# First gate and up product of the last stage, issued inside the last step of the attention ahead of it

### What does this kernel compute?

```python
def _L1_ffn_ref(x, w_gate, w_up, w_down):           # 704 x 256, 704 x 256, 256 x 704
    def fp4_quant_dequant(x):                       # blocks of 16 along the last axis
        xb = x.reshape(shape[:-1] + (shape[-1] // 16, 16))
        scale = jnp.maximum(jnp.max(jnp.abs(xb), axis=-1, keepdims=True) / 6.0, 1e-12)
        q = _GRID[jnp.searchsorted(_MID, jnp.abs(xb / scale))] * jnp.sign(xb) * scale
    gate = fp4_linear(x, w_gate)                    # both sides rounded to the grid first
    y = fp4_linear(x, w_up)
    return fp4_linear(jax.nn.silu(gate) * y, w_down)
...
x = x + _L1_xattn_ref(_layernorm(x), ctx_1024, ctx_1024, mask, ...)    # stage c, 16 heads
x = x + _L1_ffn_ref(_layernorm(x), w_gate, w_up, w_down)               # stage d
```

### Which lines change?

The operands of the first gate and up product (`xqT`, `ps_g`, `ps_x`) are allocated once for both stages, in place of the attention's own `qT`, `ps_s` and `ps_x`. The first tile's turn, split, gate and up product and silu, the second tile's turn, and the rounding and rescaling of step -3 move from stage d's first steps into stage c's last two steps. The helpers `turned_x`, `high_x`, `low_x`, `gate_up` and `silu` are the former inner functions of stage d, moved and unchanged in what they issue.

```diff
+        xqT = [place(held_c, "xqT_" + n, [P, DC, P], FP32R) for n in ("high", "low")]
+        ps_g, ps_x = bank(held_c, "ps_g", -(-2 * F // BANK)), bank(held_c, "ps_x")
...
+        def gate_up(pe, t):
+            pe.wait_ge(xT_low, t + 1)
+            if later(t):
+                pe.wait_ge(h_done, t)
+            for a in (BANK, 0, 2 * BANK):
+                z = min(a + BANK, 2 * F)
+                for c in range(DC):
+                    mm = split_product(nc, ps_g[:, a:z].rearrange("p (r n) -> p r n", n=P), [x[:, c, :] for x in xqT],
+                                       [w[:, a // P:z // P, c * P:(c + 1) * P] for w in wff], c == 0, c == DC - 1)
+                if a == 0:
+                    mm.then_inc(gate_done, 1)
+            mm.then_inc(gu_done, 1)
...
 # stage c, gpsimd, at the end
                         divided(pool, -2, 0)
-                        for k in (UNITS - 1, UNITS):
-                            low_weights(k)
+                        low_weights(UNITS - 1)
+                        rescaled(pool, -3, 1)
+                        low_weights(UNITS)
...
 # stage c, tensor, step t
                                 out_product(t - 2)
+                            if is_tile(t, T):
+                                turned_x(pe, 0, 0)
                             if is_tile(t, T + 1):
                                 turn_weights(UNITS)
+                                pe.wait_ge(masked, NG * T)
+                                gate_up(pe, 0)
+                                turned_x(pe, 1, 1)
...
 # stage c, scalar, step t
                                 out_transposes(t - 2)
+                            if is_tile(t, T + 1):
+                                high_x(act, 0)
...
                                 high_weights(UNITS)
+                                act.wait_ge(o_done, T)
+                                silu(act, 0)
...
 # stage c, vector, step t
                                 low_out(t - 2)
+                            if is_tile(t, T + 1):
+                                low_x(dve, 0)
...
                                 residual(t - 2)
+                            if is_tile(t, T + 1):
+                                rounded(dve, -3, 1)
...
 # stage d, vector, step i
-                        if has(i - 2):
+                        if has(i - 2) and not is_tile(i, -1):
                             rounded(dve, i - 2, u, ps_b)
...
-                        if valid(i + 1):
-                            low_x(i + 1)
+                        if valid(i + 1) and not is_tile(i, -1):
+                            low_x(dve, i + 1)
...
 # stage d, gpsimd, step i
-                        if has(i - 2):
+                        if has(i - 2) and not is_tile(i, -1):
                             rescaled(pool, i - 2, u)
...
 # stage d, tensor, step i
-                        if valid(i):
-                            gate_up(i)
-                        if valid(i + 1):
-                            transposes(i + 1, 1 - u)
+                        if valid(i) and not is_tile(i, 0):
+                            gate_up(pe, i)
+                        if valid(i + 1) and not (is_tile(i, -1) or is_tile(i, 0)):
+                            turned_x(pe, i + 1, 1 - u)
...
 # stage d, scalar, step i
-                        if valid(i):
-                            gate_up(i)
-                        if valid(i + 1):
-                            front(i + 1)
+                        if valid(i) and not is_tile(i, 0):
+                            silu(act, i)
+                        if valid(i + 1) and not is_tile(i, -1):
+                            high_x(act, i + 1)
```

More of the change, by code:

```diff
@@ L1264, in build @@
         rstd_done = folds["d"][2]
+        xqT = [place(held_c, "xqT_" + n, [P, DC, P], FP32R) for n in ("high", "low")]
+        ps_g, ps_x = bank(held_c, "ps_g", -(-2 * F // BANK)), bank(held_c, "ps_x")
+        gate, upper = ps_g[:, 0:F], ps_g[:, F:2 * F]
+        sg = work[:, 0:F]
         twice_done, near_done, gate_done = sem("d_twice_done"), sem("q_near_done"), sem("d_gate_done")
@@ L1388, in repeated, with turned_x, high_x, low_x @@
             nc.scalar.activation(qout[u][:, 0:HALF], qout[u][:, HALF:P], ACT.Copy).then_inc(twice_done, 1)
+        def turned_x(pe, t, u):
+            pe.wait_ge(q_done, count(t - AHEAD))
+            if later(t):
+                pe.wait_ge(xT_low, t)
+            for c in range(DC):
+                mm = nc.tensor.transpose(ps_x[:, c * P:(c + 1) * P], qout[u][:, (FC + c) * P:(FC + c + 1) * P], ident[:])
+            mm.then_inc(xT_done, 1)
+        def high_x(act, t):
+            act.wait_ge(xT_done, t + 1)
+            if later(t):
+                act.wait_ge(gu_done, t)
+            nc.scalar.activation(xqT[0][:], ps_x[:, 0:D].rearrange("p (c n) -> p c n", c=DC), ACT.Copy).then_inc(xT_out, 1)
+        def low_x(dve, t):
+            dve.wait_ge(xT_out, t + 1)
+            if later(t):
+                dve.wait_ge(gu_done, t)
+            nc.vector.tensor_tensor(xqT[1][:], ps_x[:, 0:D].rearrange("p (c n) -> p c n", c=DC), xqT[0][:],
+                                    ALU.subtract).then_inc(xT_low, 1)
+        def gate_up(pe, t):
+            pe.wait_ge(xT_low, t + 1)
+            if later(t):
+                pe.wait_ge(h_done, t)
+            for a in (BANK, 0, 2 * BANK):
+                z = min(a + BANK, 2 * F)
+                for c in range(DC):
+                    mm = split_product(nc, ps_g[:, a:z].rearrange("p (r n) -> p r n", n=P), [x[:, c, :] for x in xqT],
[3 more added lines that the diff above has]
+            mm.then_inc(gu_done, 1)
+        def silu(act, t):
+            act.wait_ge(gate_done, t + 1)
+            if later(t):
+                act.wait_ge(h_done, t)
+            nc.scalar.activation(sg, gate, ACT.Silu).then_inc(silu_done, 1)
         def attention_c():
@@ L1393, in attention_c @@
                 pT, xnT = (work[:, a:a + n * P].rearrange("p (c n) -> p c n", n=P) for a, n in ((0, KC), (KC * P, DC)))
-                qT, onT = ([place(tmp, f"c_{m}T_" + n, [P, DC, P], FP32R) for n in ("high", "low")] for m in ("q", "on"))
+                qT, onT = xqT, [place(tmp, "c_onT_" + n, [P, DC, P], FP32R) for n in ("high", "low")]
                 mn, rs = (place(tmp, "c_" + n, [P, H]) for n in ("mn", "rs"))
                 on = work[:, (KC + DC) * P:(KC + DC) * P + D]
-                ps_s = bank(tmp, "c_ps_s", 3)
+                ps_s = ps_g
                 ps_p = [bank(tmp, f"c_ps_p{n}") for n in range(2)]
-                ps_x = bank(tmp, "c_ps_x")
                 ps_o = bank(tmp, "c_ps_o")
@@ L1863, in build @@
         with ExitStack() as tmp:
-            xqT = [place(tmp, "xqT_" + n, [P, DC, P], FP32R) for n in ("high", "low")]
             hqT = [[place(tmp, f"hqT{u}_" + n, [P, FC, P], FP32R) for n in ("high", "low")] for u in range(2)]
-            sg = work[:, 0:F]
-            ps_g = bank(tmp, "d_ps_g", -(-2 * F // BANK))
-            ps_x = bank(tmp, "d_ps_x")
             ps_h = bank(tmp, "d_ps_h", 2)
@@ L1871, in build @@
             ps_b = bank(tmp, "d_ps_b")
-            gate, upper = ps_g[:, 0:F], ps_g[:, F:2 * F]
             FIRST, LO, HI, LAST = -1, BEHIND + 1, T - BEHIND - 1, T + BEHIND
@@ L1890, in _ @@
                 def _(dve):
[L1891 to L1896, removed]
                     def low_h(t, u):
@@ L1952, in _ @@
                 def _(pe):
[L1953 to L1972, removed]
                     def hidden(t, u):
@@ L2014, in _ @@
                 def _(act):
[L2015 to L2026, removed]
                     def hidden(t, u):
```

### What does the profiler show before the change?

One profiled execution on the slowest core, in us unless ns is written; L12 is line 12 of the kernel. 1 busy time (PEld: TensorE's weight loads), 2 busy tenths in 40 slices (PEclk: granted clock), 3 DMA queues, 4 the chain that ended last, 5 costly groups with the idle time before them and its releaser, 6 DMA issues. The chain is left out here.

```text
span 945.7 us, 19314 instructions
## 1 busy us (share of the span) xinstructions
PE 891.4 (94%) x6022; PEld 824.7 (87%) x6022; DVE 737.4 (78%) x1668; ACT 563.2 (60%) x1921; POOL 422.0 (45%) x353
## 2 busy tenths in 40 slices
PE   7989999999999979978999999999977999999996
PEld 5889899999999968866899999999966888888896
DVE  3768787778677752586898888888858999999996
ACT  3677788788788864521555555655544555455442
POOL 3343354434223356311454655555634545545542
PEclk9989999999999998998999999999959999999999
DMA  9400100100000012100000000000000000000001
GB/s 287 143 1 2 28 1 2 28 1 2 23 1 2 1 35 108 12 3 1 1 0 0 0 0 0 0 0 1 1 3 1 12 22 17 17 22 17 17 24 34
DMA packets 28427, 20.58 MB, mean 22 GB/s; under 512 B 15005, under 2 KB 27214, under 8 KB 28238
## 3 DMA queue, kind: packets, MB, share of 16 engines
q1 hardware_dynamic: 28366, 19.83, 7.0%
HBM read 15.24 MB, written 4.19 MB: 21 GB/s over the span
## 5 line engine op out<-in xcount | busy, mean ns | idle before, releaser
L608 ACT ACTIVATE sx<-sx,mn 128x77 f32<-128x77 f32 x512 | 176.5, 354 | 15.3 <-DVE mn L727 15.3
L419 POOL TENSOR_TENSOR sx<-sx,rs 128x1232 f32<-128x1232 f32 x32 | 72.0, 2251 | 116.9 <-DVE rs L734 116.9
L608 ACT ACTIVATION_READ_ACCUMULATOR sx<-sx,mn 128x1 f32 x512 | 99.5, 194 | 0.0
L1660 ACT ACTIVATE c_sx<-c_sx,factor 128x1232 f32<-128x1232 f32 x32 | 42.4, 1326 | 89.5 <-POOL c_sx L1463 89.5
L1381 POOL TENSOR_TENSOR q_out<-q_grid,q_scale 128x960 f32<-128x960 f32 (+2 forms) x37 | 59.5, 1607 | 80.0 <-DVE q_grid L1368 80.0
L127 PE MATMUL d_ps_g<-wff_high,xqT_high 128*128 128x512 f32 (+1 forms) x192 | 76.1, 396 | 8.9 <-DVE xqT_low L1895 8.7
L535 PE MATMUL a_ps_y<-VO_high,pT_high 128*128 128x256 f32 x320 | 81.4, 294 | 0.4 <-ACT pT_high L598 0.4
L1334 POOL TENSOR_TENSOR q_v<-q_in,q_inv 128x960 f32<-128x960 f32 (+2 forms) x37 | 59.4, 1605 | 46.4 <-DVE q_inv L1327 46.4
L1463 POOL TENSOR_TENSOR c_sx<-c_sx,c_mn 128x1232 f32<-128x1232 f32 x32 | 72.0, 2250 | 14.0 <-DVE c_mn L1753 14.0
L1569 PE MATMUL c_ps_o<-VB,work 128*128 (+4 forms) x640 | 77.0, 278 | 0.6 <-DVE c_onT_low L1735 0.6
L1569 PEld LDWEIGHTS c_ps_o<-VB,work 128*128 128x128 f32 (+1 forms) x640 | 76.2, 197 | 1.3 <-issue 0.9
(11 more groups left out here) (235 smaller groups left out, 2721.8 us busy)
## 6 DMA issues: line engine op xcount, KB each, us to landing
X<-in_x SPq DMA_DIRECT2D x4, 1024.0 KB, 9.2
out<-X SPq DMA_DIRECT2D x32, 128.0 KB, 1.7
wnat<-in_ffn SPq DMA_DIRECT2D x1, 2112.0 KB, 11.1
mask<-in_mask_a SPq DMA_DIRECT2D x4, 308.0 KB, 5.8
mask<-in_mask_c SPq DMA_DIRECT2D x4, 308.0 KB, 6.9
X<-in_L_WkT SPq DMA_DIRECT2D x2, 512.0 KB, 5.2
X<-in_L_WvT SPq DMA_DIRECT2D x2, 512.0 KB, 9.9
work<-in_L_Wq SPq DMA_DIRECT2D x1, 1024.0 KB, 9.4
```

What stands on the lines that cost most here:

```text
L419: nc.gpsimd.tensor_tensor(by_head(sx[:, t % 2, :]), by_head(sx[:, t % 2, :]), rs[:].unsqueeze(2).to_broadcast([P, H, NK]), ALU.mult).then_ ...
L608: op = nc.scalar.activation(s, s, ACT.Exp, bias=mn[:, k:k + 1], scale=-1.0, accum_out=sm[:, k:k + 1])
```

### How long did it take before?

| | us |
|---|---|
| median of 3 runs (lowest, highest) | 943.31 (943.04, 947.01) |
| profiled execution's own time | 947.54 |
| its span | 945.7 |
| TensorE busy in the span | 891.4 (94%) |
| VectorE busy | 737.4 (78%) |
| ScalarE busy | 563.2 (60%) |
| GpSimd busy | 422.0 (45%) |
| mean granted TensorE clock | 0.971 of full |

### Did it help?

Run time went up by 0.51%.

The changed kernel takes 949.88 us (median of 10 runs, 945.55 to 951.97) against 945.14 us (10 runs, 941.52 to 948.39) of the kernel before: ratio 1.0051, 95% interval 1.0032 to 1.0069. By that ratio it is slower by 4.8 us, with 3.0 to 6.5 inside the interval. The profiled execution took 951.5 us, its span is 949.7 us against 945.7.

What follows compares the result with a forecast made beforehand. The prediction took vector work left behind the block boundary to delay the second product, with TensorE idle and at half clock: 943.3 + 1.5 + 1.4 = 946.2 us, range 943.2 to 948.8.

Steps and rivals of the forecast that it cites:

- the later start: Second gate and up product, behind the block boundary: starts at 712.3 instead of 710.78, adding 1.5 us.
- the base: Time of the kernel before, to which the forecast added its losses: 943.3 us.
- The first product, issued at 699.0 at half clock, ends near 704.7.: First gate and up product, moved behind the last weight turn: clock back four microseconds later, so it lasts about 5.7 us.
- The block closes near 705.4, the vector chain behind it takes 5.6 us, the first multiplication falls at 711.0, the second product starts at 712.3.: Attention block's end: vector work behind it, in program order, delays the second product from 710.78, by 1.5 us.
- The clock's fall in the gap adds up to 1.9 us, weighted 1.4.: Second product: TensorE, idle about 7 us before it, expected at half clock again, adding up to 1.9 us, weighted 1.4.
- Nothing behind absorbs the delay.: Behind the second product: each step hangs on the one before, so the 1.5 and 1.4 us reach the total.
- The way to no loss: First product at full clock takes 4.1 us, block closes at 703.8, second starts at 710.7, clock holds: 943.2 us.

### Why was the prediction right in its mechanism and wrong in its size?

The cause of the measured 4.8 us: with the first gate and up product inside the attention block, the block closes at 705.3 us from the start of the span instead of 700.8, and the vector and GpSimd work behind it, no longer hidden by that product, leaves TensorE idle for 7.91 us. 1.3 us of the loss is the later start of the second product; 2.8 us is that product with most of it at half clock (6.88 us against 4.11, counted to the multiplication behind it). In the traces these make 4.0 us from the start of the span.

The forecast of 946.2 us lies 3.7 us under the measured 949.88. Half of that, 1.8 us, is the base and not the change: 943.3 was the median of three runs of the kernel before, and ten runs gave 945.14. The other half is the loss: 2.9 us were forecast (1.5 for the later start, 1.4 for the clock), and the medians differ by 4.7.

- *The first product, issued at 699.0 at half clock, ends near 704.7.* It ran from 698.84 to 703.75: 4.9 us and not 5.7, since the clock came back at 701. The sum gained nothing by that, because silu on ScalarE, which the prediction left out, ran behind a table load from 704.24 to 705.00 and held the block.
- *The block closes near 705.4, the vector chain behind it takes 5.6 us, the first multiplication falls at 711.0, the second product starts at 712.3.* Measured 705.3, 5.5, 710.76 and 712.04. Right in the path, the vector chain, and in its length: the later start is 1.26 us where 1.5 was said. That the block closed when forecast is in part luck, since the product ended 1 us early and the silu that was left out made up for it.
- *The clock's fall in the gap adds up to 1.9 us, weighted 1.4.* This is the step that failed. The fall came, as expected, but the sum capped its price at what the first product had lost before the change (6.0 us against 4.1), with the clock back four microseconds in, and then scaled it down by a chance. In the changed kernel the clock rose only when the second product was nearly done, and the price was 2.8 us, twice the term. With 26 unused matmuls of 512 columns in the gap the second product started as late as without them (13.36 us behind TensorE's last turn of weights, 13.48 without) but took 4.1 us, and the ratio to the kernel before fell from 1.0051 to 1.0012 (0.9992 to 1.0032).
- *Nothing behind absorbs the delay.* Right: from the second multiplication to the end all five profiled kernels took 230.8 to 230.9 us.
- *The way to no loss was the clock back at the start of the first product, and holding through the gap.* Neither came: the clock rose about 2 us into that product, and it fell in the gap of 7.91 us, as it did with the vector chain moved ahead in one of 3.71 us. Even with the clock held, 0.9 us of the loss is left, as the kernel with the extra matmuls shows in its trace.

That the early product, and not the rounding, turn and split that moved along with it, costs the time was shown by putting it back behind the boundary, with its silu and the turn of the second tile: 945.3 us, ratio 0.9987 (0.9967 to 1.0008). That the vector work behind the boundary sets the delay was shown by moving it ahead of the boundary as well: 944.13 us, ratio 0.9984 (0.9966 to 1.0002). Neither interval excludes 1.0, so neither is shown to be faster than the kernel before; both are clear of the changed kernel's (1.0032 to 1.0069).

From TensorE's last turn of weights to the second multiplication the traces account for 3.8 us, the times for 4.8 (3.0 to 6.5). The traces' figure lies inside that interval; where the rest of the 4.8 comes from, if it is more than scatter, stays open.

### What carries over to other kernels?

Work moved ahead of a boundary that all engines leave together can move the boundary itself, here by 4.5 us, and lay bare the work on other engines that used to run beside it. In this kernel the loss went only when that work went ahead too, with the first multiplication 1.06 us behind the boundary in place of 5.46, or when the move was taken back. Ask of each engine what it will do between the boundary and the next hand-over, and move that chain first. When a gap opens on TensorE, add the clock to its price, and do not cap it at the one case seen: here it was 2.8 us on a product of 4.1, where the case seen had cost 1.9. Had the clock stayed low to the product's end, it would have been about 3.3 us, an estimate from the spacing of its matmuls (12 at 0.43 us in place of 0.23, 6 at 0.32 in place of 0.17).

### What did the runs show of the hardware?

In windows of one microsecond over the five profiled executions the granted clock had two levels only, 0.50 and 1.00, with values between only in windows that hold a change from one to the other. In the changed kernel it was still full from 705 to 706 us, with TensorE idle since 704.1, and half from 708 on, with no matmul between. The Trainium skill, "TensorE: Matmul & The Clock Gate", section "HAM oscillation — how this bites in real kernels", describes the same for a kernel that waits for a DMA between its groups of matmuls: the clock drops in the wait, and the next group starts slow. The trace agrees: 7.91 us of waiting, and the next matmuls of 512 columns start 0.43 us apart where it is 0.23 at full clock.

What I had not expected is how unevenly the clock comes back. Counted from the first of them to the turn behind them, the same eighteen matmuls take 3.9 us at full clock. Started at half clock right behind other matmuls, as the first product is in the changed kernel, with the extra matmuls and with the vector chain moved ahead, they took 4.8 to 4.9 us in all three. Started at half clock behind an idle stretch, they took 5.4 us (3.71 us idle, second product with the vector chain moved ahead), 5.8 (2.08 idle, first product of the kernel before), 6.4 (3.07 idle, first product put back) and 6.7 (7.91 idle, second product of the changed kernel). So the time lost ran from 0.9 to 2.8 us, least where TensorE had been at work just before, and not in the order of the idle times. The same page, section "What's actually happening", states that the number of slow matmuls before the rise differs from run to run of one kernel. No run here shows that, since each kernel has one trace; whether the spread among the four is chance or comes from what each did before stays open. Until it is known, a range is the better price of one fall than the figure of a single trace.

Busy in the profile is not the same as full clock: in the kernel before TensorE counts as busy for all of 690 to 695 us, at a granted clock of 0.50 (the number before the last two).

```profile
690.00:695.00 5.00, 5.00 (x24) 4.80 (x23) 2.78 (x9) 0.55 (x2) 1.24 (x2) 0.50 0.00 0
```
